# A hybrid block on eight cores: where the scan's result and its gate have channels on partitions, and where attention's last value products stand

## The chip, the cores and the metric
One Trainium2 chip, eight cores, one launch. Each core computes one of the eight sequences of the batch, so there is no traffic between cores. The metric is the device time of the slowest core in microseconds, the median over runs. A core has five engines with a queue of instructions each: TensorE (PE), VectorE (DVE), ScalarE (ACT), GpSimd (POOL) and SyncE (SP, which issues transfers). Everything below that stands in one queue runs in the order in which it is written.

## The reference
The input is 8 x 256 x 128. Four residual steps follow one another, each on the layer-normed rows:

```python
x = x + mamba(_layernorm(x))          # in_proj, causal conv of 4 taps, silu, scan, layer norm, gate, out_proj
x = x + ffn(_layernorm(x))            # one shared and eight routed experts, top 2, hidden 512
x = x + attention(_layernorm(x))      # 16 heads of 8 channels, latent q/kv, causal softmax
x = x + ffn(_layernorm(x))            # the same experts again
```

What the change touches in the first step is its end, and in the third its end:

```python
h = A_bar * h + dt_t[..., None, None] * B_t[:, :, None, :] * x_t[..., None]
y_t = jnp.einsum('bhpn,bhn->bhp', h, C_t) + D[None, :, None] * x_t
...
y = _layernorm(y, ln_w, ln_b)         # over the 256 channels of a row
y = y * jax.nn.silu(z)
output = y @ out_proj_w.T
...
attn = jax.nn.softmax(scores + causal, axis=-1)
ctx = jnp.einsum('bhqk,bhkd->bhqd', attn, v_c)
```

## The kernel before, in words
A core holds its 256 rows as two tiles of 128 (C = 2), the 256 inner channels of the scan as two blocks of 128 (KI = 2), and four heads of 64 channels (NH = 4). PSUM is one tensor `PS` of eight banks of 512 numbers per partition. All synchronisation is by semaphores written out by hand, and the order within each engine is the order of the calls: `mamba_pe`, `moe_pe(0)`, `attn_pe`, `moe_pe(1)` on PE, and functions of like names on the others. No scheduler reorders anything.

**The scan's end.** The scan is done as a masked product. DVE makes the decays `dec` with running scans (L1263, L1264) and weighs them with the products of B and C into `mix`, one head after the other (L1269). PE first adds the skip term (L819), then multiplies `mix` with `xdt`; the result `y` has rows on partitions: tile 0 in bank 0, tile 1 in bank 1 (L824, L828, L829, 64 columns each). DVE takes mean and variance of each row (L1281, L1283), and subtracts the mean and multiplies by the gate `z_act` in one operation (L1285). The product is turned on PE (L857), copied out of PSUM (ACT L550 for tile 0, DVE L1288 for tile 1), and multiplied with the output weights `wo_w` (L863). The part of the norm's bias takes a path of its own: the gate is turned (L842), copied (L546), and multiplied with `wo_b` (L849). DVE adds this bias part to the residual (L1324), then the output times the reciprocal standard deviation `yrs` (L1329), takes the statistics for the next layer norm (L1334, L1338) and normalises (L1214) once ACT has the roots (L500, L502). The rows are turned again (L904) and the experts begin (L913).

POOL meanwhile works through the expert weights: it subtracts the rounded high part of each from the raw one (L359), the high part coming from ACT (L507, `round_high`) or POOL (L355). POOL's other task there is to scale output weights (L410). SP issues the experts' loads, each behind a semaphore of this stage (L319 to L335).

**The experts.** PE streams 18 units of 12 products of 256 columns; ACT rounds (L576, L577), DVE takes the rests `h_lo` (L1364) and sums the gated experts in `acc` (L1415, L1420). Gates go to memory and come back spread over partitions.

**Attention's end.** `values(g)` multiplies the probabilities of head group g with its values, four heads in four strips of 32 partitions of one bank (L1121). Each group is copied out (`o_t`: ACT L665 for groups 0 and 3, DVE L1562 for 1 and 2), turned (L1182 for groups 0 and 1, L1192 for 2 and 3), divided by its sums (L1547, L1551) and added to the residual X (L1558), in two halves. Then come the statistics (L1207) and, on PE, idle products that keep it busy (L732) around the turning of X (L738).

## Time and profile before

| | us |
|---|---|
| median of 3 runs (114.03 to 114.69) | 114.04 |
| the profiled execution | 114.11 |
| span of its slowest core, core 6 | 112.4 |
| spans of the eight cores | 111.0 to 112.4 |
| PE busy in the span | 105.3 (94%) |
| DVE busy | 80.0 (71%) |
| ACT busy | 77.9 (69%) |
| POOL busy | 51.8 (46%) |

The span runs from a core's first to its last instruction; what lies around it is 1.7 us. The page's row of the granted TensorE clock is full in all 40 slices. The chain that ended last lies 72% on PE, 9% on DVE, 7% on ACT and 6% in transfers. PE's largest share of it is the experts. Between 18 and 28 us (the scan's end) and between 76 and 83 us (attention's end) it goes back and forth between PE, DVE and ACT.

### The profile page before, as it was taken

What the parts mean: (1) busy time and instruction counts of PE and PEld (TensorE: products, weight loads), DVE (VectorE), ACT (ScalarE), POOL (GpSimd) and SP (SyncE); (2) the same over time, 40 slices, a digit from 0 to 9 for tenths busy, and PEclk for the clock granted to TensorE, in tenths of its full rate; (3) what the DMA queues carried; (4) which work ended last, traced back from release to release, by engine and by line L of the source; (5) the groups of instructions that cost most, each with busy time, mean ns of one, the idle gap of its engine ahead of it and who ended that gap; (6) DMA issues with size and microseconds to landing.
All of it is one profiled execution on the core that took longest, in us unless ns stands there. A gap on an engine that the chain in (4) does not pass through costs nothing.

```text
span 112.4 us, 2347 instructions; the slowest of 8 cores (111.0 to 112.4 us)
## 1 busy us (share of the span) xinstructions
PE 105.3 (94%) x812; PEld 87.4 (78%) x812; DVE 80.0 (71%) x228; ACT 77.9 (69%) x176; POOL 51.8 (46%) x76
## 2 busy tenths in 40 slices
PE   5999999999999999899998999999889999999990
PEld 2268779886999999799784646665459999999980
DVE  2456499778288548999766799914664895897782
ACT  1554744538979999987457997873187987777730
POOL 6179202999999989999901465460000000000000
PEclk9999999999999999999999999999999999999999
DMA  1860029984584045000000000000000002700001
GB/s 43 126 222 0 0 61 407 262 242 156 187 203 182 0 141 233 3 0 6 0 0 0 3 0 6 0 0 0 6 0 0 0 3 106 276 0 0 0 0 47
DMA packets 3083, 8.20 MB, mean 73 GB/s; under 512 B 608, under 2 KB 1280, under 8 KB 3072
## 3 DMA queue, kind: packets, MB, share of 16 engines
q1 hardware_dynamic: 2768, 7.86, 22.0%
q10 hardware_dynamic: 304, 0.20, 1.0%
q8 instruction: 6, 0.10, 0.4%
q14 instruction: 5, 0.04, 0.1%
HBM read 7.91 MB, written 0.15 MB: 72 GB/s over the span
## 4 chain that ended last, share of the span: by engine, by line
PE 72%; DVE 9%; ACT 7%; DMA 6%; issue 3%; POOL 0%; DVEq 0%; ACTq 0%; POOLq 0%
PE PS L732 8%; PE PS L947 7%; PE PS L913 6%; PE PS L948 6%; PE PS L918 6%; PE PS L949 6%; PE PS L914 6%; DMA gates_b<-gates_d 4%; PE PS L1121 2%; DMA gates_d<-gates_t 2%; PE PS L1011 2%; PE PS L760 2%; PE PS L1086 2%; DVE acc L1420 1%; PE PS L781 1%
## 5 line engine op out<-in xcount | busy, mean ns | idle before, releaser
L1364 DVE TENSOR_TENSOR h_lo<-PS,h_hi 128x512 fp32r<-128x512 f32 x34 | 23.1, 686 | 9.2 <-ACT PS L577 8.9
L359 POOL TENSOR_TENSOR w_lo<-raw,w_hi 128x512 fp32r<-128x512 f32 x18 | 22.9, 1287 | 8.5 <-ACT w_hi L507 7.8
L576 ACT ACTIVATE h_hi<-PS 128x512 fp32r<-128x512 f32 (+1 forms) x38 | 22.2, 584 | 4.7 <-PE PS L918 4.7
L947 PE MATMUL PS<-h_hi,w_hi 128*128 128x256 f32 x72 | 20.5, 285 | 0.5 <-DVE h_lo L1364 0.5
L913 PE MATMUL PS<-XH,w_hi 128*128 128x256 f32 x72 | 20.4, 284 | 0.4 <-DVE XH L1356 0.4
L577 ACT ACTIVATE PS<-PS 128x512 f32<-128x512 f32 x34 | 20.6, 606 | 0.0
L918 PE MATMUL PS<-XL,w_hi 128*128 128x256 f32 x72 | 20.3, 282 | 0.0
L949 PE MATMUL PS<-h_lo,w_hi 128*128 128x256 f32 x72 | 20.1, 279 | 0.0
L948 PE MATMUL PS<-h_hi,w_lo 128*128 128x256 f32 x72 | 20.1, 279 | 0.0
L914 PE MATMUL PS<-XH,w_lo 128*128 128x256 f32 x72 | 20.0, 279 | 0.0
L947 PEld LDWEIGHTS PS<-h_hi,w_hi 128*128 128x128 f32 x72 | 13.5, 188 | 0.9 <-DVE h_lo L1364 0.7
L913 PEld LDWEIGHTS PS<-XH,w_hi 128*128 128x128 f32 x72 | 13.5, 188 | 0.6 <-DVE XH L1356 0.6
L732 PE MATMUL PS<-still 128*128 128x512 bf16 (+1 forms) x43 | 12.8, 439 | 1.3 <-DVE still L1291 1.3
L918 PEld LDWEIGHTS PS<-XL,w_hi 128*128 128x128 f32 x72 | 13.5, 188 | 0.0
L914 PEld LDWEIGHTS PS<-XH,w_lo 128*128 128x128 f32 x72 | 13.5, 188 | 0.0
L948 PEld LDWEIGHTS PS<-h_hi,w_lo 128*128 128x128 f32 x72 | 13.5, 188 | 0.0
L949 PEld LDWEIGHTS PS<-h_lo,w_hi 128*128 128x128 f32 x72 | 13.5, 188 | 0.0
L732 PEld LDWEIGHTS PS<-still 128*128 128x128 bf16 x43 | 4.5, 111 | 6.0 <-issue 2.2
L507 ACT CAST w_hi<-raw 128x512 fp32r<-128x512 f32 x12 | 7.3, 626 | 1.5 <-DMA raw<-moe_w 1.5
L1420 DVE TENSOR_TENSOR acc<-acc,gy 128x256 f32<-128x256 f32 x14 | 7.3, 524 | 0.1
L1415 DVE TENSOR_TENSOR gy<-gates_b,PS 128x256 f32<-128x256 f32 x14 | 5.8, 414 | 1.4 <-DMA gates_b<-gates_d 0.9
L495 ACT ACT_TABLE_LOAD x3 | 3.8, 1283 | 2.3 <-issue 2.3
(240 smaller groups left out, 202.9 us busy)
## 6 DMA issues: line engine op xcount, KB each, us to landing
raw<-moe_w SPq DMA_DIRECT2D x9, 512.0 KB, 4.7
gates_b<-gates_d SPq DMA_DIRECT2D x2, 768.0 KB, 6.1
mamba_s<-mamba_w SPq DMA_DIRECT2D x1, 662.0 KB, 5.8
gates_b<-gates_d SPq DMA_DIRECT2D x2, 256.0 KB, 4.5
w_gate_s<-gate_in_w SPq DMA_DIRECT2D x1, 128.0 KB, 4.6
front_s<-front_w SPq DMA_DIRECT2D x1, 67.0 KB, 3.0
front_s<-front_w ACTq DMA_DIRECT2D x1, 67.0 KB, 4.9
X<-x SPq DMA_DIRECT2D x1, 64.0 KB, 2.3
```

What stands on the lines that cost most here:

```text
L359: pool.tensor_tensor(w_lo[:, k, part, :], raw[:, k, part, :], w_hi[:, k, part, :].bitcast(F32), ALU.subtract).then_inc(s_w_lo, 1)
L576: act.activation(h_hi[:, n % RING, cols], PS[:, n % RING, cols], ACT.Silu)
L577: act.activation(whole(n, cols), PS[:, n % RING, cols], ACT.Silu).then_inc(m_hi[m], 1)
L732: pe.matmul(PS[:, bank, 0:cols], still[:, 0:P], still[:, 0:cols], start=True, stop=True)
L913: pe.matmul(o, hi, XH[:, :], start=True, stop=False)
L914: pe.matmul(o, lo, XH[:, :], start=False, stop=False)
L918: return pe.matmul(o, hi, XL[:, :], start=False, stop=True)
L947: pe.matmul(o, hi, a_hi, start=h == 0 and i == 0, stop=False)
L948: pe.matmul(o, lo, a_hi, start=False, stop=False)
L949: mm = pe.matmul(o, hi, a_lo, start=False, stop=h == 1 and i == 1)
L1364: dve.tensor_tensor(h_lo[:, n % RING, cols], whole(n, cols), h_hi[:, n % RING, cols].bitcast(F32), ALU.subtract).then_inc(m_lo[m], 1)
L1420: dve.tensor_tensor(acc[:, :], acc[:, :], gy[:, e % 2, :], ALU.add).then_inc(m_acc[m], 1)
```

## The change
Three things are rearranged.

1. The scan's result has channels on partitions. `scan_rows(k)` computes block k of `y` as 128 channels by 256 rows in bank k: the two heads of the block take the partitions 0 to 63 and 64 to 127 of the same bank, `xdt` is the stationary operand with 64 columns, and `mix` streams with 256 and 128 columns. The skip term is two products of 256 columns in place of four of 128. ACT copies each block to `y_t`; PE turns the copy back to rows, for the statistics alone.
2. The gate is computed with channels on partitions at once, so it isn't turned. DVE multiplies the unnormalised result in PSUM by the gate (`gate(k)`), which is already the stationary operand of the output product. The mean is taken off afterwards: `gate_alone(c, k)` multiplies the gate with `-wo_w` and `wo_b` side by side (256 columns), DVE scales the first half by the row's mean (`mean_part`), adds the output product (`less_mean`), and adds it times `yrs` to X (`add_output`). POOL scales six blocks of output weights in place of four. The rounding of expert 1's second part on ACT stands behind the two new copies.
3. In attention `values(3)` stands ahead of all turnings and uses bank 7, so it waits for DVE's copy of group 1. The eight turnings go to the banks 0 to 3. Reciprocal, division and addition are done once for all groups.

PE, from the skip products to the tiny attention products (`ident` turns; `wo_b`, `wo_w`, `wo_z` are the scaled output weights). Before:

```order
L819 MATMUL PS<-skip_d,xs_t 128x128 [waits s_skip]
L819 MATMUL PS<-skip_d,xs_t 128x128 x3
L824 MATMUL PS<-xdt,mix 128x64 [waits s_mix]
L828 MATMUL PS<-xdt,mix 128x64
L829 MATMUL PS<-xdt,mix 128x64
...
L842 MATMUL PS<-ident,z_act 128x128 x2
L857 MATMUL PS<-ident,gated 128x128 [waits s_gated]
...
L849 MATMUL PS<-wo_b,z_t 128x128 [waits s_zt,s_wo]
...
L863 MATMUL PS<-wo_w,g_t 128x128 [waits s_gt]
```

and after:

```order
L819 MATMUL PS<-xs_t,skip_d 128x256 [waits s_skip]
L819 MATMUL PS<-xs_t,skip_d 128x256
L823 MATMUL PS<-wo_z,z_act 128x256 [waits s_wo,s_mix]
L823 MATMUL PS<-wo_z,z_act 128x256
L833 MATMUL PS<-mix,xdt 64x256 [waits s_mix]
L833 MATMUL PS<-mix,xdt 64x256
L836 MATMUL PS<-mix,xdt 64x128 x2
...
L842 MATMUL PS<-ident,y_t 128x128 [waits s_yc]
L842 MATMUL PS<-ident,y_t 128x128
L823 MATMUL PS<-wo_z,z_act 128x256
...
L848 MATMUL PS<-wo_w,gated 128x128 [waits s_wo,s_gated]
```

(The group of L833 and L836 comes twice, once for each channel block, and so does the pair of turnings with a gate product behind it.) The twelve products of 64 columns became four of 256 and four of 128 on half the partitions, and between them and the output products stand turnings of a copy of `y` instead of turnings of the gated rows.

DVE, the same place, in the changed kernel (before it was statistics, moments and gating of tile 0, then of tile 1, a copy, and the additions):

```order
L1275 TENSOR_TENSOR gated<-PS,z_act 128x256 [waits s_yc]
L1270 TENSOR_TENSOR X<-X,PS 128x128 [waits s_ob_ps]
L1275 TENSOR_TENSOR gated<-PS,z_act 128x256 [waits s_yc]
L1282 BN_STATS yst<-PS 128x6 [waits s_yr_ps] x2
L1285 BN_AGGR ymv<-yst 128x2 [waits s_yst]
L1270 TENSOR_TENSOR X<-X,PS 128x128 [waits s_ob_ps]
L1285 BN_AGGR ymv<-yst 128x2 [waits s_yst]
L1322 TENSOR_SCALAR y_mean<-PS,ymv 128x128 [waits s_ymv] x2
L1328 TENSOR_TENSOR PS<-y_mean,PS 128x128 [waits s_o_ps,s_mean] x2
L1333 SCALAR_TENSOR_TENSOR X<-PS,yrs,X 128x128 [waits s_xb,s_less,s_yrs]
L1333 SCALAR_TENSOR_TENSOR X<-PS,yrs,X 128x128 [waits s_xb,s_less]
```

The statistics now stand behind both gatings, and four operations of 128 columns (`y_mean` and the sum with it) are new between the moments and the residual.

DVE at attention's end (`o_t` copies values out, `den` holds reciprocal sums, `o_r` the divided rows). Before:

```order
L1562 COPY o_t<-PS 128x256 [waits s_pv]
L1547 RECIPROCAL den<-PS 128x16 [waits s_or]
L1551 TENSOR_TENSOR o_r<-PS,den 128x128 [waits s_div]
L1558 TENSOR_TENSOR X<-X,o_r 128x2x64 [waits s_x2,s_div]
L1562 COPY o_t<-PS 128x256 [waits s_pv]
L1547 RECIPROCAL den<-PS 128x16 [waits s_or]
L1551 TENSOR_TENSOR o_r<-PS,den 128x128 [waits s_div]
L1558 TENSOR_TENSOR X<-X,o_r 128x2x64 [waits s_x2,s_div]
```

and after:

```order
L1547 CAST q_t<-PS 128x256 [waits s_q2_ps]
L1551 COPY o_t<-PS 128x256 [waits s_pv] x2
L1557 RECIPROCAL den<-PS 128x32 [waits s_or]
L1559 TENSOR_TENSOR o_r<-PS,den 128x256 [waits s_div]
L1564 TENSOR_TENSOR X<-X,o_r 128x2x2x64 [waits s_x2,s_div]
```

Nothing stands between the two copies any more, and the three operations behind them have twice the elements.

The core of the diff:

```diff
-                for c in range(C):
-                    first = TAPS - 1 + c * P
-                    mm = pe.matmul(PS[:, 4, c * DI:(c + 1) * DI], xn_t[:, first:first + P], w_gate_s[:, :],
+                for k in range(KI):
+                    mm = pe.matmul(PS[:, 4, k * T:(k + 1) * T], w_gate_s[:, k * P:(k + 1) * P], xn_t[:, TAPS - 1:],
...
+                def gate_alone(c, k):
+                    mm = pe.matmul(PS[:, 4 + c, 0:2 * D], z_act[:, k, rows(c)], wo_z[:, k, :, :].rearrange("p a n -> p (a n)"),
+                                   start=k == 0, stop=k == KI - 1)
...
+                def scan_rows(k):
+                    pe.wait_ge(s_mix, 2 * (k + 1))
+                    for i in range(2):
+                        own = slice((2 * k + i) * HP, (2 * k + i + 1) * HP)
+                        pe.matmul(PS[lanes[i], k, 0:T], xdt[:, 0, own], mix[:, 2 * k + i, 0:T], start=False, stop=False)
+                    for i in range(2):
+                        own = slice((2 * k + i) * HP, (2 * k + i + 1) * HP)
+                        mm = pe.matmul(PS[lanes[i], k, P:T], xdt[:, 1, own], mix[:, 2 * k + i, T:DEC], start=False, stop=True)
+                    mm.then_inc(s_y_ps, 1)
+                def turned_scan(k):
+                    pe.wait_ge(s_yc, k + 1)
+                    for c in range(C):
+                        mm = pe.transpose(PS[:, 2 + c, k * P:(k + 1) * P], y_t[:, k, rows(c)], eye)
+                        if k == KI - 1:
+                            mm.then_inc(s_yr_ps, 1)
+                def output(c):
                     for k in range(KI):
+                        mm = pe.matmul(PS[:, 6 + c, 0:D], gated[:, k, rows(c)], wo_w[:, k, :], start=k == 0, stop=k == KI - 1)
...
+                gate_alone(0, 0)
+                gate_alone(0, 1)
+                scan_rows(0)
+                scan_rows(1)
+                turned_scan(0)
+                gate_alone(1, 0)
+                turned_scan(1)
+                gate_alone(1, 1)
+                pe.wait_ge(s_gated, KI)
+                pe.wait_ge(s_wo, 3 * KI)
                 output(0)
-                norm_biases(1)
                 output(1)
+                pe.wait_ge(s_yst, C)
...
                 values(2)
+                pe.wait_ge(s_ot_d, 1)
+                values(3)
...
-                values(NG - 1)
...
-                        mm = pe.transpose(PS[:, 4 + c, (g - 2) * P:(g - 1) * P], o_t[:, g, rows(c)], eye)
+                        mm = pe.transpose(PS[:, 2 + c, (g - 2) * P:(g - 1) * P], o_t[:, g, rows(c)], eye)
...
-                dve.wait_ge(s_gt_ps, C)
-                dve.tensor_copy(g_t[:, 1, :], PS[:, 3, 0:DI]).then_inc(s_gt_d, 1)
...
+                def mean_part(c):
+                    dve.wait_ge(s_ymv, c + 1)
+                    dve.tensor_scalar(y_mean[:, c, :], PS[:, 4 + c, 0:D], ymv[:, c, 0:1], None, ALU.mult).then_inc(s_mean, 1)
+                def less_mean(c):
+                    dve.wait_ge(s_mean, c + 1)
+                    dve.wait_ge(s_o_ps, c + 1)
+                    dve.tensor_tensor(PS[:, 6 + c, D:2 * D], y_mean[:, c, :], PS[:, 6 + c, 0:D], ALU.add).then_inc(s_less, 1)
```

## Rows read from the trace of the kernel before

**Rows 1.** Span and granted clock of the slowest of the eight cores.

```profile
core 6: 112.4 us, clock 1.000
```

**Rows 2.** Chain that ended last, core 6: start, length, what; a two-product piece.

```profile
15.80 0.87 PE PS L781 x4
```

**Rows 3.** Timeline, core 6: start, length, engine, line, operation, count, idle before.

```profile
18.11 0.97 PEld L819 LDWEIGHTS PS<-skip_d,xs_t 128*128 128x128 f32 x8
...
19.00 0.30 PEld L824 LDWEIGHTS PS<-xdt,mix 128*128 128x128 f32 x2
...
19.02 4.97 POOL L359 TENSOR_TENSOR w_lo<-raw,w_hi 128x512 fp32r<-128x512 f32 x4 [7.20 <-ACT w_hi L507]
19.05 1.46 DVE L1269 TENSOR_TENSOR mix<-dec,PS 128x384 f32<-128x384 f32 x3
...
20.39 0.61 PE L824 MATMUL PS<-xdt,mix 128*128 128x64 f32 x4
...
21.04 0.43 DVE L1281 BATCH_NORM_STATS2 yst<-PS 128x6 f32<-128x256 f32 x1 [0.54 <-PE PS L824]
...
22.16 0.37 ACT L546 COPY z_t<-PS 128x256 f32<-128x256 f32 x1 [1.30 <-PE PS L842]
...
25.86 0.20 ACT L500 ACTIVATE ln_lg<-ln_mv 128x1 f32<-128x1 f32 x1
...
25.96 0.18 DVE L1338 BATCH_NORM_AGGREGATE ln_mv<-ln_st 128x2 f32<-128x6 f32 x1
...
26.30 0.67 DVE L1214 SCALAR_TENSOR_TENSOR xn<-X,ln_mv,PS 128x128 f32<-128x128 f32 x2
```

**Rows 4.** DVE groups between 14 and 28 us: count, busy, mean ns, idle.

```profile
L1269 DVE TENSOR_TENSOR mix<-dec,PS 128x384 f32<-128x384 f32 x4 | 2.0, 538 | 0.0
...
L1281 DVE BATCH_NORM_STATS2 yst<-PS 128x6 f32<-128x256 f32 x2 | 0.9, 428 | 0.5 <-PE PS L824 0.5
...
L1329 DVE SCALAR_TENSOR_TENSOR X<-PS,yrs,X 128x128 f32<-128x128 f32 x2 | 0.7, 344 | 0.1
...
L1324 DVE TENSOR_TENSOR X<-X,PS 128x128 f32<-128x128 f32 x2 | 0.6, 278 | 0.0
```

**Rows 5.** Timeline of attention's end, core 6.

```profile
75.62 1.24 PEld L1121 LDWEIGHTS PS<-probs,v_pad 128*32 128x32 f32 x32 [0.23 <-issue]
...
76.55 0.42 DVE L1562 COPY o_t<-PS 128x256 f32<-128x256 f32 x1 [2.37 <-PE PS L1121]
77.09 0.42 PEld L1182 LDWEIGHTS PS<-ident,o_t 128*128 128x128 f32 x4 [0.23 <-issue]
...
77.68 0.59 PEld L1121 LDWEIGHTS PS<-probs,v_pad 128*32 128x32 f32 x16 [0.17 <-issue]
...
78.61 0.37 ACT L665 COPY o_t<-PS 128x256 f32<-128x256 f32 x1 [1.93 <-PE PS L1121]
...
79.09 0.42 PEld L1192 LDWEIGHTS PS<-ident,o_t 128*128 128x128 f32 x4 [0.82 <-DVE o_t L1562]
...
79.79 0.26 DVE L1547 RECIPROCAL den<-PS 128x16 f32<-128x16 f32 x1 [0.75 <-PE PS L1192]
...
80.73 0.29 DVE L1207 BATCH_NORM_STATS2 ln_st<-X 128x6 f32<-128x128 f32 x1
```

**Rows 6.** DVE groups of the second expert stage, 82 us to the end.

```profile
L1415 DVE TENSOR_TENSOR gy<-gates_b,PS 128x256 f32<-128x256 f32 x7 | 2.9, 419 | 1.0 <-PE PS L949 0.6 <-DMA gates_b<-gates_d 0.5
L1420 DVE TENSOR_TENSOR acc<-acc,gy 128x256 f32<-128x256 f32 x7 | 2.9, 416 | 0.0
```

**Rows 7.** Timeline of the first expert stage, core 6, DVE and POOL.

```profile
43.70 1.30 POOL L359 TENSOR_TENSOR w_lo<-raw,w_hi 128x512 fp32r<-128x512 f32 x1 [0.21 <-ACT w_hi L507]
...
43.73 1.55 DVE L1420 TENSOR_TENSOR acc<-acc,gy 128x256 f32<-128x256 f32 x1
```

**Rows 8.** What PE waited for, core 6, one entry: total, times, longest.

```profile
PE PS L947 <- DVE h_lo L1364: 0.5, 1, 0.5
```

**Rows 9.** Timeline of core 3, the same addition.

```profile
43.16 0.91 DVE L1420 TENSOR_TENSOR acc<-acc,gy 128x256 f32<-128x256 f32 x1
```

More of the change, by code:

```diff
@@ L327, in _ @@
             expert(4)
[L328 removed]
+            sp.wait_ge(s_gated, KI)
             expert(5)
@@ L539, in mamba_act, with scanned @@
                     act.copy(c_t[:, k, :], PS[:, (1, 7)[k], 0:T]).then_inc(s_bct, 1)
-                for k in range(EARLY):
-                    for part in range(2):
-                        round_high(k, part)
-                def turned_gate(c):
-                    act.wait_ge(s_zt_ps, c + 1)
-                    act.copy(z_t[:, c, :], PS[:, 5 + c, 0:DI]).then_inc(s_zt, 1)
-                turned_gate(0)
-                act.wait_ge(s_gt_ps, 1)
-                act.copy(g_t[:, 0, :], PS[:, 2, 0:DI]).then_inc(s_gt, 1)
-                turned_gate(1)
+                def scanned(k):
+                    act.wait_ge(s_y_ps, k + 1)
+                    act.copy(y_t[:, k, :], PS[:, k, 0:T]).then_inc(s_yc, 1)
+                round_high(0, 0)
+                round_high(0, 1)
+                round_high(1, 0)
+                for k in range(KI):
+                    scanned(k)
+                round_high(1, 1)
                 act.wait_ge(s_ymv, C)
@@ L762, in mamba_pe @@
                 pe.wait_ge(s_gw, 16)
-                for c in range(C):
-                    first = TAPS - 1 + c * P
-                    mm = pe.matmul(PS[:, 4, c * DI:(c + 1) * DI], xn_t[:, first:first + P], w_gate_s[:, :],
+                for k in range(KI):
+                    mm = pe.matmul(PS[:, 4, k * T:(k + 1) * T], w_gate_s[:, k * P:(k + 1) * P], xn_t[:, TAPS - 1:],
                                    start=True, stop=True)
@@ L816, in mamba_pe @@
                 pe.wait_ge(s_skip, KI)
-                for c in range(C):
-                    for k in range(KI):
-                        pe.matmul(PS[:, c, k * P:(k + 1) * P], xs_t[:, k, rows(c)], skip_d[:, k, :], start=k == 0, stop=False)
-                def y_first(h):
-                    pe.wait_ge(s_mix, h + 1)
-                    own = slice(h * HP, (h + 1) * HP)
-                    return pe.matmul(PS[:, 0, own], mix[:, h, 0:P], xdt[:, 0, own], start=False, stop=h == NH - 1)
-                def y_second(h):
-                    own = slice(h * HP, (h + 1) * HP)
-                    pe.matmul(PS[:, 1, own], mix[:, h, P:T], xdt[:, 0, own], start=False, stop=False)
-                    return pe.matmul(PS[:, 1, own], mix[:, h, T:DEC], xdt[:, 1, own], start=False, stop=h == NH - 1)
@@ L860, in output @@
-                def output(c):
-                    pe.wait_ge((s_gt, s_gt_d)[c], 1)
-                    for k in range(KI):
-                        mm = pe.matmul(PS[:, 5 + c, 0:D], g_t[:, c, k * P:(k + 1) * P], wo_w[:, k, :],
-                                       start=k == 0, stop=k == KI - 1)
+                for k in range(KI):
+                    pe.matmul(PS[:, k, 0:T], skip_d[:, k, :], xs_t[:, k, :], start=True, stop=False)
+                def gate_alone(c, k):
+                    mm = pe.matmul(PS[:, 4 + c, 0:2 * D], z_act[:, k, rows(c)], wo_z[:, k, :, :].rearrange("p a n -> p (a n)"),
+                                   start=k == 0, stop=k == KI - 1)
+                    if k == KI - 1:
+                        mm.then_inc(s_ob_ps, 1)
@@ L1338, in row_moments @@
                     dve.bn_aggr(ln_mv[:, c, :], ln_st[:, c, :]).then_inc(s_mv, 1)
-                add_bias(0)
+                mean_part(0)
+                mean_part(1)
+                less_mean(0)
+                less_mean(1)
+                dve.wait_ge(s_yrs, 1)
                 add_output(0)
-                add_bias(1)
+                add_output(1)
                 row_stats(0)
-                add_output(1)
+                row_stats(1)
                 row_moments(0)
-                row_stats(1)
                 row_moments(1)
@@ L1564, in attn_dve @@
                 values_out(1)
-                sums(0)
-                divided(0)
-                added(0)
                 values_out(2)
-                sums(1)
-                divided(1)
-                added(1)
+                row_values = PS[:, 0:2 * C, 0:2 * P].rearrange("p t (h e) -> p t h e", e=SLOT)
+                dve.wait_ge(s_or, 2)
+                dve.reciprocal(den[:, :, :], row_values[:, :, :, HD]).then_inc(s_div, 1)
+                dve.wait_ge(s_div, 1)
+                dve.tensor_tensor(o_r[:, :, :, :], row_values[:, :, :, 0:HD],
+                                  den[:, :, :].unsqueeze(3).broadcast_to((P, 2 * C, H // 2, HD)), ALU.mult).then_inc(s_div, 1)
+                dve.wait_ge(s_div, 2)
+                dve.wait_ge(s_x2, 1)
+                own = X[:, :, :].rearrange("p c (a n) -> p a c n", a=2)
+                dve.tensor_tensor(own, own, o_r[:, :, :, :].rearrange("p (a c) h e -> p a c (h e)", a=2),
+                                  ALU.add).then_inc(s_ox, 2)
                 dve.wait_ge(s_ox, 2)
```

103 lines of the change are left out of this document (34 added, 69 removed).

## The prediction
> **What bounds the kernel now.** I first read the spans and the clock of each core: core 6 is the slowest at 112.4 us, its granted clock is full [rows 1], so PE runs at 2.4 GHz all through and nothing that follows rests on the clock. The profiled execution took 114.11 us, 1.7 us more than that span; the median of three runs is 114.04. The chain of waits then tells where time can be won. Most of it is PE streaming experts, which the change doesn't touch. But at the scan's end and at attention's end no engine is full: the work passes from one to the next, and each hand-over counts. There the timeline must be followed operation by operation. The question at both places is when the following experts can start, so I carry one clock through the changed order and compare it with a mark of before: `xn` complete at the scan's end, and the first statistics (L1207) at attention's end.
>
> **Rates used.** A full-precision product of 256 columns takes 0.87 / 2 = 0.435 us [rows 2]; one of 128 columns half, about 0.22; a turning of 128 columns 0.11 (four weight loads in 0.42 [rows 5]). A result can be read some 0.16 us after the next product has started: L824's last four end at 20.39 + 0.61 = 21.00 and DVE starts at 21.04 [rows 3]. DVE operations with nothing between them overlap: three weighings take 1.46 us, not 3 x 0.538 [rows 3, 4], so each starts 0.08 before its predecessor ends. One that needs its predecessor's result starts 0.03 after it.
>
> **Scan's end, PE.** Up to the skip products nothing moves. Four skip products of 128 columns become two of 256: their loads stood from 18.11, the next ones from 19.00 [rows 3], 0.89 us, and 2 x 0.435 = 0.87 is the same. Then `gate_alone(0, 0)` and `(0, 1)` take 0.87, from 19.10 to 19.97. They are new ahead of the scan, but not free: heads 0 and 1 are weighed by 19.6, two thirds into L1269's three that end at 20.51 [rows 3]. PE is thus about 0.4 us late for `scan_rows(0)`.
>
> What two heads in two strips of 64 partitions cost, the trace of before doesn't show. If they run side by side, a block costs 0.435 + 0.22 = 0.65; if one after the other, 1.30. The nearest row is attention's: there each group is four strips of 32, 256 and then 128 columns, and 32 loads take 1.24 us for two groups, about 0.65 for one [rows 5]. That is the time of a single strip, so four run side by side, and I take 0.65 for two. Between the strips' work and ordinary products loads pause: strips to turnings, the next load is 1.47 us after the first where 1.30 were streamed [rows 5]. I take 0.12 of PE's time for each of the two changes of shape, between nothing and the 0.23 of that row.
>
> So `scan_rows(0)` runs from 20.10 to 20.75, `scan_rows(1)`, whose heads are ready at 20.51, to 21.40. Readable: 20.91 and 21.56. ACT copies each block in 0.37 (as L546 [rows 3]): 20.95 to 21.32 and 21.60 to 21.97. PE turns block 0 from 21.52 to 21.74, does `gate_alone(1, 0)` to 22.17, and turns block 1, for which the copy is ready, from 22.17. Tile 0's rows are readable at about 22.48. Meanwhile DVE gates block 0 (0.42, as L1415 [rows 6], from 21.38), adds the bias (0.28), and gates block 1 until 22.44. The statistics start at 22.52. Before they started at 21.04 [rows 3]: **1.5 us later**.
>
> **Scan's end, DVE.** What followed there took 26.14 - 21.04 = 5.1 us to the last moment of the new X [rows 3]. Now: statistics 0.43 twice, moments, second bias, moments; `mean_part` twice (nearest is L1329, 128 columns with a scalar, 0.344), `less_mean` twice (0.28 by L1324; that it writes PSUM I price at nothing), `add_output` twice, statistics twice (0.29), moments twice [rows 4]. With the overlap of 0.08 and the waits of 0.03 the starts come to 0, 0.35, 0.70, 0.80, 1.00, 1.10, 1.36, 1.62, 1.83, 2.04, 2.30, 2.56, 2.76, 2.96, 3.07, and the last ends at 3.25. PE is done with both outputs by 23.9, 1.3 us behind the start, so `less_mean` at 1.62 finds them; ACT's root is ready at about 1.75, before `add_output` at 2.04. The end is 22.52 + 3.25 = 25.77, against 26.14. The round trip (turn, copy, multiply, add) of 5.1 us falls to 3.25, but it starts 1.5 later: 0.37 is won.
>
> ACT gives back some of it. Its four small operations (L500, L502) began at 25.86, before the last moments were there at 26.14, and `xn` was complete 1.11 us behind their start, at 26.30 + 0.67 = 26.97 [rows 3]. Now they begin when the first moments end, at 25.70, and `xn` is complete at 26.81: **0.16 us** earlier.
>
> Costs at nothing here: POOL's two more scalings lie in its idle 7.20 us before 19.02 [rows 3], and PE doesn't ask for them before 19.1. The rounding of expert 1's second part now stands behind ACT's copies, at 22.0 to 22.6; POOL takes 4.97 / 4 = 1.24 us for each part from 19.02 [rows 3] and comes to it at 22.7. If ACT were 0.2 us later still, POOL would wait for it, and every subtraction behind it would shift. SP's load of expert 5 goes out one microsecond earlier, and shares the queue with expert 4's.
>
> **Attention's end.** `values(3)` follows `values(2)` without a change of shape. It waits for the copy of group 1, which ends at 76.97 [rows 5]; the loads of `values(2)` end at 76.86, so it starts at about 77.05 in place of 77.68. The first turnings' loads follow 0.82 later, as 0.59 and the 0.23 pause [rows 5]: 77.87. DVE, free between, copies group 2 (0.42, when its products end near 77.1) by 77.6; ACT copies group 3 0.93 after its loads begin (77.68 to 78.61 [rows 5]), from 77.98 to 78.35, while the seventh turning comes at 78.53. So all eight turnings run through. Four turnings take 0.70 from the first load to the reciprocal (79.09 to 79.79 [rows 5]), eight 0.70 + 0.44 = 1.14: the reciprocal starts at 79.01, **0.78 earlier**.
>
> Against that the three DVE operations behind it double. They took 80.73 - 79.79 = 0.94 [rows 5]. The reciprocal of 32 in place of 16: between 0.26 and 0.35, I take 0.30; the other two 0.42 each (L1415 with PSUM, L1420 without [rows 6]). With gaps 1.26: 0.32 is given back. **0.46 is won.** The idle products behind still end before the turning of X needs PE.
>
> **Sum.** 0.16 + 0.46 = 0.62; 114.11 - 0.62 = 113.49, and from the median of 114.04, which is 0.07 below, **113.4 us**.
>
> **A rule against it.** Loads before and after the strips stand still for 0.23 us [rows 5]. The Trainium skill ("TensorEngine Tiling (Array Packing)", Tiling Modes, Key Properties) says that a change of tiling mode drains TensorE. The scan's end had no such change between skip and output; it gets two. By the rule with a whole 0.23 each, the scan's end would win nothing (0.16 - 0.22), and the time be 113.6; without any, 0.40 and 113.2. The trace agrees with the pause; its cost on the path is what I halve.
>
> **Rivals.**
> 1. *The strips of 64 run one after the other.* Each block then costs 1.30, and as turning, copy and statistics hang on it, both 0.65 come late: 1.30 - 0.62 = 0.68 slower, **114.8**. It decides as soon as a block takes 0.31 longer than I say. For it: no row has 64-wide strips. Against: four strips of 32 cost the time of one. Chance 0.08.
> 2. *DVE and POOL fall on each other differently.* In the first expert stage the addition of two SBUF operands takes 1.55 us where POOL's subtraction starts 0.03 before it [rows 7], and 0.42 where POOL is idle [rows 6]; PE loses 0.5 us [rows 8]. On core 3 it takes 0.91 [rows 9], and PE there waits for nothing. A stage that starts 0.16 earlier can meet POOL in another phase: the 0.5 goes (**112.9**), or PE waits another 0.5 (**113.9**). The Trainium skill ("SBUF — State Buffer", SBUF: two separate sides) calls the port pair of the two an exclusive lock; the trace agrees by the 1.55. The new DVE operations all read PSUM and meet no such wait. Chance 0.15, halves each way.
> 3. *Only one place pays.* If attention's gain holds but the added hand-overs (a copy, two shapes) eat the scan's and 0.2 more, 113.7; if it is the scan's alone, 113.9. Chance 0.12.
> 4. *The scan's end wins more.* PE's lateness there is all queue: with shape changes free and the statistics at 22.1, bounded only by head 3 at 20.51, 0.6 is won there, and 1.06 in all, **113.0**; with attention's reciprocal at its cheap end **112.8**. Chance 0.12.
>
> **Numbers.** The forecast has 0.53. Its own range is 113.1 to 113.8. The range that leaves out no more than 2 in 10 reaches to the cases at 112.9 and 113.9 and part of the slow one: 112.7 to 114.4. A change of 1% is 1.14 us, about what a measurement here tells from none: faster than 112.90 needs rival 4's end or the lock resolved on top of the forecast, 0.16; slower than 115.18 needs serial strips and another stall, 0.06; within 0.78.
>
> **What the changed profile would show.** Loads of L833 and L836 together 0.65 per block, the first from 20.1; statistics L1282 at 22.5, 1.5 later than before; moments of X done at 25.8; the first experts' product about 0.16 earlier; L1110's loads without a break through three groups; the reciprocal 0.8 earlier, with 0.3 us or less; the next statistics 0.46 earlier; PE's wait for `h_lo` still 0.5. A block of 1.3 us, a pause in the eight turnings, or an expert stage of another length would prove a step wrong.

## The result and the profile after

The changed kernel takes **113.45 us** (median of 15 runs, the lowest 113.16), the kernel before in the same session 114.19: a ratio of **0.9939**, 95% interval 0.9924 to 0.9955, so 0.7 us faster with an interval of 0.5 to 0.9. Forecast were 113.4 us and "within 1%". (In some runs the cores of a die show a granted clock of 0.83; the comparisons leave these runs out, and where an experiment's profile has such cores, the others are read and named.)

The spans, one row for each core, of which the slowest and one of the fastest:

```profile
core 0: 110.8 us, clock 1.000
...
core 7: 111.7 us, clock 1.000
```

They answer to [rows 1]: the slowest core went from 112.4 to 111.7, at full clock. But a core's span also holds the wait for its first weights: at the skip products the cores stood up to 1.4 us apart in before and 0.6 in after. So from here on the two kernels are compared by distances on one core from that core's own first skip load (L819), and averaged over the cores:

| from the first skip load to | before | after | predicted |
|---|---|---|---|
| first statistics of y | 2.93 | 4.40 | 4.41 |
| xn complete | 8.86 | 8.54 | 8.70 |
| first expert product | 9.78 | 9.41 | 9.62 |
| end of DVE's work | 92.27 | 91.61 | 91.65 |

The second distance chain begins at the first load of the value products of groups 1 and 2:

| from that load to | before | after | predicted |
|---|---|---|---|
| (from the first expert product to it) | 47.75 | 47.80 | 47.75 |
| last or only reciprocal | 4.16 | 3.33 | 3.39 |
| first statistics of the new X | 5.10 | 4.69 | 4.65 |
| first product of the second experts | 7.60 | 7.19 | 7.14 |

The scan's end in the timeline of after, core 0, whose first skip load stands at 17.28 (columns as in [rows 3]):

```profile
18.22 1.45 DVE L1259 TENSOR_TENSOR mix<-dec,PS 128x384 f32<-128x384 f32 x3
...
19.20 0.20 PEld L833 LDWEIGHTS PS<-mix,xdt 128*64 128x64 f32 x4 [0.33 <-DVE mix L1259]
19.21 0.65 PE L833 MATMUL PS<-mix,xdt 128*64 128x256 f32 x4
...
19.91 0.60 PE L833 MATMUL PS<-mix,xdt 128*64 128x256 f32 x4
20.12 0.37 ACT L546 COPY y_t<-PS 128x256 f32<-128x256 f32 x1
...
20.53 0.42 DVE L1275 TENSOR_TENSOR gated<-PS,z_act 128x256 f32<-128x256 f32 x1 [0.85 <-ACT y_t L546]
20.66 0.20 PEld L842 LDWEIGHTS PS<-ident,y_t 128*128 128x128 f32 x2 [0.17 <-ACT y_t L546]
...
21.68 0.76 DVE L1282 BATCH_NORM_STATS2 yst<-PS 128x6 f32<-128x256 f32 x2
...
22.70 0.58 DVE L1322 TENSOR_SCALAR y_mean<-PS,ymv 128x128 f32<-128x128 f32 x2
...
23.19 0.48 DVE L1328 TENSOR_TENSOR PS<-y_mean,PS 128x128 f32<-128x128 f32 x2
...
23.59 0.61 DVE L1333 SCALAR_TENSOR_TENSOR X<-PS,yrs,X 128x128 f32<-128x128 f32 x2
...
24.50 0.30 DVE L1342 BATCH_NORM_AGGREGATE ln_mv<-ln_st 128x2 f32<-128x6 f32 x2
...
24.70 0.20 ACT L503 ACTIVATE ln_lg<-ln_mv 128x1 f32<-128x1 f32 x1 [0.85 <-DVE ln_mv L1342]
...
25.14 0.68 DVE L1204 SCALAR_TENSOR_TENSOR xn<-X,ln_mv,PS 128x128 f32<-128x128 f32 x2 [0.30 <-ACT PS L505]
```

Three things are to be seen against [rows 3]. The blocks of two strips follow each other after 0.70 us (19.21 and 19.91). The statistics stand 4.40 behind the first skip load. And from their start DVE has no gap any more until the moments are complete at 24.80: 3.12 us of operations, where before 5.10 passed.

Attention's end, core 7 (the load row stands at 75.13, answering to the first of [rows 5]):

```profile
75.13 1.24 PEld L1110 LDWEIGHTS PS<-probs,v_pad 128*32 128x32 f32 x32 [0.23 <-issue]
...
76.53 0.59 PEld L1110 LDWEIGHTS PS<-probs,v_pad 128*32 128x32 f32 x16 [0.17 <-DVE o_t L1551]
...
77.32 0.42 PEld L1173 LDWEIGHTS PS<-ident,o_t 128*128 128x128 f32 x4 [0.20 <-issue]
...
77.46 0.37 ACT L667 COPY o_t<-PS 128x256 f32<-128x256 f32 x1 [1.28 <-PE PS L1110]
77.71 0.47 PEld L1182 LDWEIGHTS PS<-ident,o_t 128*128 128x128 f32 x4
...
78.45 0.36 DVE L1557 RECIPROCAL den<-PS 128x32 f32<-128x32 f32 x1 [1.32 <-PE PS L1182]
78.84 0.42 DVE L1559 TENSOR_TENSOR o_r<-PS,den 128x256 f32<-128x256 f32 x1
79.36 0.43 DVE L1564 TENSOR_TENSOR X<-X,o_r 128x256 f32<-128x256 f32 x1
```

All eight turnings run through (their loads from 77.32 to 78.18), and one reciprocal starts 0.7 us behind the first load of the last four. From it to the statistics at 79.82 it is 1.37 us.

The stage between, where the prediction left a stall of 0.5 us in place, core 4:

```profile
42.52 1.30 POOL L359 TENSOR_TENSOR w_lo<-raw,w_hi 128x512 fp32r<-128x512 f32 x1 [0.23 <-ACT w_hi L510]
42.55 1.55 DVE L1427 TENSOR_TENSOR acc<-acc,gy 128x256 f32<-128x256 f32 x1
...
45.09 0.39 PE L936 MATMUL PS<-h_hi,w_hi 128*128 128x256 f32 x1 [0.59 <-DVE h_lo L1371]
```

It is the picture of [rows 7, 8], with POOL again 0.03 us ahead and the addition at 1.55. Not on all cores: the first addition of `gy` to `acc` took 1.53 to 1.55 on five cores before and 1.50 to 1.55 on four after, and 0.69 to 1.05 and 0.41 to 1.41 on the others, depending on when the gates landed. On all sixteen but the one with 0.41, where DVE came first, it ends 0.27 to 0.30 us behind the end of POOL's subtraction. The stage as a whole is 47.7 to 47.8 us long on fifteen of the sixteen, whatever that addition took; on the sixteenth, the one with 0.41, it is 48.1.

### The profile page after: what moved, and what is told of

It is laid out like the page before. It is cut to its first block, busy times and chain, and to the rows that moved or that the text cites. A ratio compares the mean times of both kernels' runs of the same rounds, so it can differ in the third digit from the quotient of the medians.

```text
span 111.7 us, 2318 instructions; the slowest of 8 cores (110.8 to 111.7 us)
## 1 busy us (share of the span) xinstructions
PE 104.2 (93%) x796; PEld 86.2 (77%) x796; DVE 78.9 (71%) x228; ACT 77.8 (70%) x175; POOL 52.4 (47%) x78
## 4 chain that ended last, share of the span: by engine, by line
PE 70%; DVE 10%; ACT 7%; DMA 7%; issue 3%; POOL 0%; DVEq 0%; ACTq 0%; POOLq 0%
PE PS L734 7%; PE PS L936 7%; PE PS L902 6%; PE PS L938 6%; PE PS L937 6%; PE PS L907 6%; PE PS L903 6%; DMA gates_b<-gates_d 4%; DMA gates_d<-gates_t 3%; PE PS L1110 3%; PE PS L1000 2%; PE PS L762 2%; PE PS L1075 2%; DVE acc L1427 1%; DVE h_lo L1371 1%
```

## The experiments

**The two halves of the change, each alone.** The first keeps attention as it was (`values(NG - 1)` behind the first turnings, three DVE operations for each half), the second keeps the scan's end as it was.

```diff
 # mam_only, against after
-                pe.wait_ge(s_ot_d, 1)
-                values(3)
 ...
+                values(NG - 1)
 ...
+                sums(0)
+                divided(0)
+                added(0)
 ...
+                sums(1)
+                divided(1)
+                added(1)
```

> Only the scan's part of the change; attention's end as before. If both places pay what the changed trace shows, the first expert product stands 9.41 us behind the first skip load as in the changed kernel (9.78 before), the stretch from the first value products' loads to the next experts stays at 7.60 us, and the time falls by about 0.35 us (ratio 0.997). Rival, the gain is attention's and the scan's part only shifts waits: 9.7 or more and ratio 1.000. Second rival, the shift makes VectorE meet GpSimd otherwise: the stretch from expert product to expert product changes by 0.2 or more against before on most cores, not only on some.

> Only attention's part of the change; the scan's end as before (9.78 us). If both places pay what the changed trace shows: from the loads of groups 1 and 2 to the next experts 7.18 us in place of 7.60, time lower by about 0.42 us (ratio 0.996). Together with the scan's part alone it should make the whole, 0.9939. Rival, attention's gain is lost behind it, in the second expert stage, where four cores of the changed kernel ran 0.19 us longer: ratio 0.998 or more, and that stretch longer on most cores.

Measured: 113.69 against 114.14 us (ratio 0.9963, interval 0.9943 to 0.9983) and 113.89 (0.9971, 0.9948 to 0.9993). In the traces the scan's half alone has its first expert product at 9.41 and `xn` at 8.54, exactly as after; attention's distances are those of before. Attention's half alone has 9.79 and 3.33, 4.69, 7.19. So the two gains, 0.37 and 0.41 us, are independent, and neither disturbs the other's place. That only one place pays (rival 3) is out.

**Do two strips of 64 run side by side?** The same products, but each strip's 256 and 128 columns issued one strip after the other:

```diff
                     for i in range(2):
                         own = slice((2 * k + i) * HP, (2 * k + i + 1) * HP)
                         pe.matmul(PS[lanes[i], k, 0:T], xdt[:, 0, own], mix[:, 2 * k + i, 0:T], start=False, stop=False)
-                    for i in range(2):
-                        own = slice((2 * k + i) * HP, (2 * k + i + 1) * HP)
                         mm = pe.matmul(PS[lanes[i], k, P:T], xdt[:, 1, own], mix[:, 2 * k + i, T:DEC], start=False, stop=True)
```

> The changed kernel with each block's strip products issued strip by strip (256 and 128 columns of the lower half, then of the upper) where the changed one alternates. If strips overlap only between neighbours of different strips, a block of 0.70 us becomes 0.9 to 1.1, the first statistics of the scan come 0.4 to 0.8 later than 4.40 behind the first skip load. If the two halves queue freely and run side by side whatever the order, nothing moves (4.40). If they never overlapped (the block's 0.70 being a matter of 64 columns costing half), nothing moves either, but then a block is made of eight equal steps.

Measured: 113.71 us in one run (before 114.14). Core 2:

```profile
19.47 0.66 PE L833 MATMUL PS<-mix,xdt 128*64 128x256 f32 x4
...
20.17 0.65 PE L833 MATMUL PS<-mix,xdt 128*64 128x256 f32 x4
...
21.99 0.76 DVE L1281 BATCH_NORM_STATS2 yst<-PS 128x6 f32<-128x256 f32 x2
```

The pitch of a block is again 0.70, and the statistics stand 4.45 behind the skip loads in place of 4.40. Two strips done one after the other would need 2 x 0.65 = 1.30, whatever the order of issue. They overlap, and what the order moves is 0.05. A last reading, that a product of 64 columns costs half and the strips still take turns, falls by the changed kernel's own trace. Core 0, the last gate product and the first product of each strip:

```profile
18.90 0.38 PE L823 MATMUL PS<-wo_z,z_act 128*128 128x256 f32 x1
19.21 0.44 PE L833 MATMUL PS<-mix,xdt 128*64 128x256 f32 x2
```

The two strips' products, 0.43 long each, lie together in 0.44, and the next pair starts 0.27 later. Rival 1 (114.8) is out.

**Is PE's queue what holds the scan?** The two gate products of tile 0 stand behind the scan's rows:

```diff
-                gate_alone(0, 0)
-                gate_alone(0, 1)
                 scan_rows(0)
                 scan_rows(1)
+                gate_alone(0, 0)
                 turned_scan(0)
+                gate_alone(0, 1)
+                turned_scan(1)
                 gate_alone(1, 0)
-                turned_scan(1)
                 gate_alone(1, 1)
```

> The changed kernel with the two blocks of the scan ahead of all four gate products, which follow between and behind the turnings. My prediction's fourth rival held that TensorE's lateness (two gate products, 0.87 us, ahead of the scan) costs up to 0.4 us at the statistics: then they come at 4.0 behind the first skip load in place of 4.40. The other theory: the last head's weighing bounds the second block anyway (it starts within 0.1 us of it in the changed trace), so the statistics move by 0.1 us at most, and the outputs come later by the gate products that are behind: no gain or a small loss at the first expert product (9.41 to 9.6).

Measured: 114.12 us, no gain over before is left. Core 2 (its skip loads at 17.45):

```profile
19.06 0.65 PE L833 MATMUL PS<-mix,xdt 128*64 128x256 f32 x4 [0.48 <-DVE mix L1259]
...
19.90 0.20 PEld L833 LDWEIGHTS PS<-mix,xdt 128*64 128x64 f32 x4 [0.21 <-DVE mix L1259]
...
20.70 0.30 PEld L823 LDWEIGHTS PS<-wo_z,z_act 128*128 128x128 f32 x2 [0.17 <-issue]
...
22.09 0.29 DVE L1270 TENSOR_TENSOR X<-X,PS 128x128 f32<-128x128 f32 x1 [1.29 <-PE PS L823]
22.30 0.42 DVE L1275 TENSOR_TENSOR gated<-PS,z_act 128x256 f32<-128x256 f32 x1
```

PE started the rows 0.3 us earlier, then waited for `mix`, so the second block came only about 0.15 earlier. Rival 4 wanted the statistics 0.4 earlier with PE's lateness gone; as they hang on the second block, it doesn't hold. (The 0.15 itself was not cashed in by any order that was run.) And a wait that neither I nor any rival had seen appeared: DVE's bias addition stands in its order between the two gatings, its bias comes with the gate products, and DVE sat 1.29 us before it with the second gating behind. The statistics came at 5.18, 0.78 later than in after, and everything with them. Not all of it is DVE's wait: with gate products now ahead of them, PE's second turnings came 0.35 later too, and would have put the statistics at 4.75; the other 0.43 is the wait. The gate products in front of the scan aren't a cost of the change but what feeds DVE's queue.

**Attention: order or merging?** First the merged operations, but `values(3)` behind the first turnings as before; then the order of after, but three operations for each half; then reciprocals and divisions in halves with one addition.

```diff
 # merge_only
-                pe.wait_ge(s_ot_d, 1)
-                values(3)
 ...
                 mm.then_inc(s_or, 1)
+                values(3)
 # ahead_halves (ahead_one_add: added(half) once, over both halves)
+                for half in range(2):
+                    sums(half)
+                    divided(half)
+                    added(half)
```

> The changed kernel with the last group's value products behind the first four turnings, as before the change; reciprocal, division and addition stay merged. If the gain is the order's and the merging costs: from the loads of groups 1 and 2 to the last reciprocal 4.0 us (3.32 changed, 4.17 before; VectorE's copy of group 2 is no longer late, so a little under before), and the three operations 1.37, so the next statistics at about 5.35 in place of 5.11 before: slower than before by 0.2. If the merging itself pays, they come at less than 5.11.

> The changed kernel with the order kept (all value products ahead) and reciprocal, division and addition in two halves as before. The first half can run while TensorE turns groups 2 and 3, but on VectorE six operations stand in a row: 0.94 each half, the first starting 0.44 us before the last turning is readable. By the trace's prices the next statistics come at 3.32 - 0.44 + 1.88 = 4.76 behind the first loads, against 4.69 in the changed kernel: merging is worth 0.07. Rival: the first half is hidden whole, then 3.32 + 0.94 = 4.26 and merging costs 0.4.

> As the one before, but only reciprocal and division in halves, and one addition. Reciprocal and division of the first half (0.62) start 0.44 before the last turning is readable, those of the second half follow, then one addition of 0.43 with its gap: 3.32 - 0.44 + 1.24 + 0.45 = 4.57 behind the first loads, 0.12 earlier than the changed kernel's 4.69. If the halves pay as predicted the first product of the second experts comes 0.12 earlier too.

Read are cores 6 and 7 of the first and 0 to 3 of the second; the third left no core that can be compared, and its edit comes back below. Distance from the value loads to the statistics: before 5.10, merging alone **5.25**, the order alone **4.65**, both (after) 4.69. So moving the value products ahead gives 0.45 by itself, and merging costs: 0.15 in the old order, where it makes the first half wait for the second, and 0.04 in the new one.

**The scan's middle operations.** In the first, ACT copies the gate product to SBUF, in a gap it has, DVE's bias addition waits for that copy, and DVE does `mean_part` and `less_mean` as one operation for each tile. In the second everything is as after, but the sum goes to SBUF, so that the addition that makes the new X (L1333) reads two tiles from SBUF and none from PSUM.

```diff
 # mean_by_act
+                    act.copy(y_mean[:, c, :], PS[:, 4 + c, 0:D]).then_inc(s_mean, 1)
...
-                    dve.tensor_tensor(PS[:, 6 + c, D:2 * D], y_mean[:, c, :], PS[:, 6 + c, 0:D], ALU.add).then_inc(s_less, 1)
+                    dve.scalar_tensor_tensor(PS[:, 6 + c, D:2 * D], y_mean[:, c, :], ymv[:, c, 0:1], PS[:, 6 + c, 0:D],
+                                             ALU.mult, ALU.add).then_inc(s_less, 1)
...
-                mean_part(0)
-                mean_part(1)
 # sum_in_sbuf
-                    dve.tensor_tensor(PS[:, 6 + c, D:2 * D], y_mean[:, c, :], PS[:, 6 + c, 0:D], ALU.add).then_inc(s_less, 1)
+                    dve.tensor_tensor(y_mean[:, c, :], y_mean[:, c, :], PS[:, 6 + c, 0:D], ALU.add).then_inc(s_less, 1)
...
-                    dve.scalar_tensor_tensor(X[:, c, :], PS[:, 6 + c, D:2 * D], yrs[:, c:c + 1], X[:, c, :],
+                    dve.scalar_tensor_tensor(X[:, c, :], y_mean[:, c, :], yrs[:, c:c + 1], X[:, c, :],
```

> The changed kernel with the gate's product with the negative weights copied out of PSUM by ScalarE ahead of time, so that VectorE scales it by the mean and adds the output in one operation per tile instead of two (one of the operands may be in PSUM, not both). If VectorE's row of operations between moments and X bounds the scan's end, 0.58 us of scaling go, until the output products bind (readable 1.4 us behind the first statistics): the last moments 0.2 us earlier (7.35 behind the first skip load in place of 7.55) and the first expert product at 9.2 in place of 9.41. If TensorE's outputs bind already, nothing moves. Rival: ScalarE's two copies make y's copies late; then the first statistics move from 4.40.

> The changed kernel with the sum of mean part and output written to SBUF, so that the addition to X has both operands in SBUF while GpSimd subtracts weights. If the two engines exclude each other there as in the expert stage, one of the two additions (0.34 us) takes up to 1.5 us on some cores and the first expert product comes up to 1.2 us later than 9.41 behind the first skip load, differently from core to core. If not, nothing moves by more than 0.05.

With the copy on ACT (cores 0 to 5) `xn` is complete at 8.40 in place of 8.54 and the first expert product at 9.27: 0.14 more. The sum in SBUF takes **117.01 us** in its one run, 2.8 above the kernel before and about 3.6 above the changed kernel, which it edits. Core 6:

```profile
23.76 1.61 DVE L1333 SCALAR_TENSOR_TENSOR X<-y_mean,yrs,X 128x128 f32<-128x128 f32 x2
...
23.82 1.41 POOL L359 TENSOR_TENSOR w_lo<-raw,w_hi 128x512 fp32r<-128x512 f32 x1
...
25.43 0.44 PE L740 MATMUL PS<-ident,X 128*128 128x128 f32 x2 [1.66 <-DVE X L1333]
```

The pair that took 0.61 takes 1.61. The first addition started 0.06 ahead of POOL's subtraction, which then took 1.41 where it takes 1.27; the second waited for it and ended at 25.37, 0.14 behind POOL's end at 25.23. That one wait of 1 us isn't all. PE stood 1.66 us for X, and then its clock fell. In the windows of core 6 (columns: busy us and count of PE, PEld, DVE, ACT, POOL, then granted clock, DMA share, GB/s):

```profile
24.00:26.00 2.00, 0.57 (x5) 0.37 (x6) 2.00 (x7) 0.14 (x2) 1.92 (x3) 0.97 0.84 262
26.00:28.00 2.00, 2.00 (x6) 0.80 (x6) 0.69 (x3) 1.92 (x6) 1.92 (x3) 0.50 0.08 33
...
34.00:36.00 2.00, 2.00 (x12) 2.00 (x11) 1.83 (x9) 1.72 (x5) 0.83 (x1) 0.50 0.70 227
36.00:38.00 2.00, 2.00 (x18) 2.00 (x18) 1.23 (x7) 1.87 (x5) 0.78 (x1) 0.97 0.44 119
```

0.50 is 1.2 GHz: from 28 to 36 us PE did 10 to 12 products in two microseconds where in after it does 18 to 20. In after, where PE on this core had 1.52 us of work from 24 to 26, the clock stayed at 1.00. The stretch at 0.50 was shorter on the other cores, the shortest some 3 us. On the average of the cores the first expert product came 2.0 us later than in after (the expectation had 1.2 at most), and on the seven cores where the low clock reached into the stage behind it, that took 0.9 to 2.0 more. DVE's end is 3.0 later than in after on the average.

**The lock in the first expert stage.** The gated output of an expert goes to the unused half of its own PSUM bank, so that the addition to `acc` reads one tile of SBUF and one of PSUM; PE takes the bank again when the addition is done:

```diff
-                        pe.wait_ge(m_gated[m], e - len(DOWN_BANKS) + 1)
+                        pe.wait_ge(m_acc[m], e - len(DOWN_BANKS) + 1)
...
-                    dve.tensor_tensor(gy[:, e % 2, :], gates_b[:, e - 1, :], o, ALU.mult).then_inc(m_gated[m], 1)
+                    dve.tensor_tensor(PS[:, down_bank(e), T:2 * T], gates_b[:, e - 1, :], o, ALU.mult).then_inc(m_gated[m], 1)
...
-                    dve.tensor_tensor(acc[:, :], acc[:, :], gy[:, e % 2, :], ALU.add).then_inc(m_acc[m], 1)
+                    dve.tensor_tensor(acc[:, :], acc[:, :], PS[:, down_bank(e), T:2 * T], ALU.add).then_inc(m_acc[m], 1)
```

> The changed kernel, but each gated expert (gates times result) is written back to the free half of its own PSUM bank instead of SBUF, so that VectorE's addition to acc reads one operand of SBUF and one of PSUM; TensorE waits for the addition, not the gating, before it reuses the bank. If the additions that take 0.6 to 1.55 us in the first expert stage wait because both VectorE and GpSimd want SBUF (my second rival's mechanism, here tested directly), none takes over 0.45 us now, TensorE's wait for h_lo there (0.3 to 0.9 us) goes, and the stretch from first expert product to the loads of value groups 1 and 2 falls from 47.8 us to the 46.9 to 47.0 us that three single cores have shown: time lower by about 0.8 us against the changed kernel, ratio to before 0.987. If the long additions come from something else (the write of acc, the gates' transfer), the stretch stays at 47.7 or more and the ratio at 0.994.

Measured: 113.11 us (4 runs; 0.9879 of before, interval 0.983 to 0.9927). Core 5:

```profile
43.21 1.29 POOL L359 TENSOR_TENSOR w_lo<-raw,w_hi 128x512 fp32r<-128x512 f32 x1 [0.23 <-ACT w_hi L510]
43.25 0.41 DVE L1427 TENSOR_TENSOR acc<-acc,PS 128x256 f32<-128x256 f32 x1
```

With POOL again 0.04 ahead, the addition takes 0.41, and on six of eight cores PE waits for `h_lo` no more: the stage is 46.9 to 47.2 long, not 47.8. On the other two, cores 0 and 1, it is 47.9 and 48.4, and there the trace names another cause. Core 1:

```profile
43.93 0.43 DVE L1422 TENSOR_TENSOR PS<-gates_b,PS 128x256 f32<-128x256 f32 x1 [2.16 <-DMA gates_b<-gates_d]
...
45.01 0.39 PE L936 MATMUL PS<-h_hi,w_hi 128*128 128x256 f32 x1 [1.17 <-DVE h_lo L1371]
```

The gates, spread over all partitions by way of DRAM, landed late, and the rest `h_lo` stood behind the gating on DVE. It is an exposure that before and after have too (core 1 of after: first addition 0.41 long, 0.9 us of waiting); the longest of this kernel's four runs, 113.99, is the profiled one.

That the addition's length is a matter of who comes first, not of load, an unintended case shows. On core 5 of the kernel with ACT's copy, DVE was there 0.15 us ahead of POOL:

```profile
43.12 0.52 DVE L1428 TENSOR_TENSOR acc<-acc,gy 128x256 f32<-128x256 f32 x1
43.27 1.51 POOL L359 TENSOR_TENSOR w_lo<-raw,w_hi 128x512 fp32r<-128x512 f32 x1
```

There the addition took 0.52 (the subtraction before, which ended at 43.35, held it for the first tenth), POOL's next subtraction 1.51 in place of 1.29, PE waited for no `h_lo`, and the stage was 46.88 long. Cleaner is core 1 of after, where no earlier subtraction was left:

```profile
44.00 0.41 DVE L1427 TENSOR_TENSOR acc<-acc,gy 128x256 f32<-128x256 f32 x1
44.02 1.54 POOL L359 TENSOR_TENSOR w_lo<-raw,w_hi 128x512 fp32r<-128x512 f32 x1 [0.23 <-ACT w_hi L510]
```

Whoever starts second is held until the other ends: DVE at a price of 1.14 us (1.55 less 0.41), POOL of 0.22 to 0.25. The Trainium skill ("SBUF — State Buffer", SBUF: two separate sides) says that the port pair is locked by whichever starts first, a DVE operation with two SBUF inputs among them when GpSimd reads SBUF; by that rule and by these rows alike, a PSUM input takes DVE out of it.

**All that paid, together.** ACT's copy, reciprocals and divisions in halves with one addition, and the gated output in PSUM.

> The changed kernel with three edits together: ScalarE copies the gate's product ahead of time (0.14 us at the scan's end, seen alone: 9.27 in place of 9.41), the gated experts go to PSUM (0.8 us if the theory holds), and at attention's end reciprocal and division in halves with one addition (alone it ran only at the lower clock; the prices say next statistics 4.57 behind the loads in place of 4.69, and halves throughout gave 4.65). Sum: 0.14 + 0.8 + 0.12 = 1.06 us under the changed kernel, so about 112.4, ratio to before 0.985. If the PSUM theory falls, 0.26 under it, ratio 0.992.

Measured: **112.27 us** (6 runs, 111.94 to 112.55; 0.983 of before, interval 0.98 to 0.9859), the fastest of all. Beside POOL the additions take 0.41 on every core, on all eight the first expert stage is 46.9 to 47.0 long, the first expert product stands at 9.27 on six cores, and attention's statistics 4.51 behind the value loads (4.69 in after). On core 4 the halved operations read:

```profile
77.21 0.26 DVE L1564 RECIPROCAL den<-PS 128x16 f32<-128x16 f32 x1 [0.89 <-PE PS L1179]
...
77.71 0.24 DVE L1564 RECIPROCAL den<-PS 128x16 f32<-128x16 f32 x1
77.99 0.29 DVE L1568 TENSOR_TENSOR o_r<-PS,den 128x128 f32<-128x128 f32 x1
78.37 0.43 DVE L1577 TENSOR_TENSOR X<-X,o_r 128x256 f32<-128x256 f32 x1
```

The first half is divided while PE turns the second, and only the addition is left whole. From the first skip load to DVE's end it is 90.50 us, 1.1 less than after: 0.14 from ACT, 0.18 from attention, 0.88 from the lock, less 0.08 that two cores lost at the scan's end. There an expert's weights landed late and ACT's roundings with them, right ahead of the copies of `y`. Core 4, whose first skip load stands at 17.70:

```profile
19.30 1.14 ACT L510 CAST w_hi<-raw 128x512 fp32r<-128x512 f32 x2 [2.63 <-DMA raw<-moe_w]
...
20.51 0.62 ACT L510 CAST w_hi<-raw 128x512 fp32r<-128x512 f32 x1
21.04 0.64 ACT L546 COPY y_t<-PS 128x256 f32<-128x256 f32 x2
```

The first copy begins 3.34 behind the skip load, where after's began at 2.84 (20.12 less 17.28), and the statistics came 0.38 late. With `y` turned through ACT, a late transfer of weights has a way to the scan's end that the order before gave it less of (this comparison is argued from the order, not tried).

## Why the prediction was right, and where not

**The place and the mechanism held.** The gain came where the hand-overs are and nowhere else: 0.37 at the scan's end and 0.41 at attention's, 0.78 in all, of which 0.66 reached DVE's end. Forecast were 0.62. The whole was right to 0.1 us, but by terms that partly cancelled: the scan's end gave 0.21 more than forecast, attention's 0.05 less, and 0.12 that no term had was lost in the expert stages.

**Scan's end, PE: right.** Block pitch 0.70 (forecast 0.65), first statistics 4.40 behind the skip loads (4.41), so the chain through strips, copy, turnings and gating was sized well. The two changes of shape were priced at 0.12 each. The loads pause 0.33 us before the strips and 0.17 behind them, and the profile puts both down to a result (`mix`, `y_t`) that had come before: heads 0 and 1 were weighed by 18.75 (the first of the three from 18.22), 0.46 before the loads of 19.20, and DVE, which waited for the same copy of `y`, started 0.13 before the loads of 20.66. With the scan's rows first the loads behind the strips pause the same 0.17 with nothing waited for (20.70, `issue`). What it costs shows in the starts of PE's products: 0.31 from the last gate product to the first strip where gate products follow each other after 0.22, and 0.20 from the last strip product to the next where 0.11 is the step. So each change costs 0.09, and the second product behind it comes another 0.05 or more late, which is the 0.05 by which the first block's 0.70 exceeds the forecast 0.65. Together that is near what was forecast. With a whole 0.23 for each the statistics would have stood at 4.63; they stood at 4.40.

**Scan's end, DVE and ACT: the term was too small, 0.16 for 0.32.** The round trip took 3.12, not 3.25. The statistics, moments and bias additions up to the first `mean_part` took 1.02 (21.68 to 22.70), where I had spaced them to 1.10; the two `mean_part` 0.49 for 0.52, the two `less_mean` 0.40 for 0.42. The other 0.03 came from ACT, which starts 0.10 before the last moments' end, not 0.07. `xn` stood 1.12 behind ACT's start, as forecast from before. Then another 0.05 that had no term at all: from `xn` to the first expert product it is 0.87 in place of 0.92.

**Attention's end: both terms were too small, and the net a little too large.** The reciprocal came 0.83 earlier, not 0.78, as group 3's loads and the turnings each started a few hundredths sooner. The three merged operations took 1.37, not 1.26: the reciprocal of 32 took 0.36, just above my upper bound of 0.35, and 0.10 passed before the addition of X, where I had 0.03. Net 0.41 for 0.46. The experiments split this net another way: the order alone gives 0.45, and the merging takes back 0.04. The forecast took the larger operations as the price of the order, which they aren't: the order can be had with the halves kept.

**The stages between: right in sum, by luck of the cores.** "PE's wait for `h_lo` still 0.5": it was 0.56 on the mean of the cores, 0.44 before, and the stage 0.05 longer. Starting the stage 0.4 us earlier moved POOL's subtractions and DVE's additions together; what moved them against each other was the landing of gates and weights, core by core. (That this is why the phase kept is argued, not tried.) The lock of rival 2 is real, and its price was underrated: taken away whole it was 0.9 us of stage, not 0.5. The 0.5 of [rows 8] is counted from the modelled end of PE's product before; on core 4 of after the product waits 0.59 by that count, and its weights are loaded after 0.79:

```profile
45.09 0.19 PEld L936 LDWEIGHTS PS<-h_hi,w_hi 128*128 128x128 f32 x1 [0.79 <-DVE h_lo L1371]
```

And the prediction misread core 3, where the addition took 0.91 [rows 9]: PE did wait for `h_lo` there, 0.14 and 0.09 us, and the stage was no shorter (47.79).

**The last stage** lost 0.07: it is 27.12 or 27.30 long, core by core, in every kernel (27.30 on one core of eight before, on four after). It isn't explained by the late gates: before, core 3 waited 1.63 us for them and had 27.11. What chooses between the two stays open.

**Small slips in the prediction.** Heads 0 and 1 are weighed one third into the three weighings, not two thirds; the time of 19.6 is right. From the median of 114.04, rival 1 comes to 114.7, not 114.8, and the first case of rival 3 to 113.8, not 113.7. Nothing hangs on them.

## What to carry to other kernels

Where work is handed from engine to engine, carry a clock through the new order and count each engine's queue, as a product moved behind another may be what a third engine's next-but-one operation waits for (DVE stood 1.29 us here, and the statistics came 0.78 later). Merge operations only where their inputs come together; keep halves apart while the second half is still being made. Before an addition of two SBUF tiles on DVE is placed beside POOL's stream, see whether one of the two can stay in PSUM.

## What the runs showed that was not expected

- **Being second costs very differently.** DVE behind POOL by 0.03 us: 1.55 for 0.41. POOL behind DVE by 0.15: 1.51 for 1.29. A start moved by less than 0.2 us decided a stage of 46.9 or 47.7 us.
- **A wait of 1 us can cost 3.** In the kernel with the sum in SBUF, PE's idle 1.66 us was followed by a granted clock of 0.50 for three to ten microseconds, core by core, and DVE's end came 3.0 us later than in after on the average of the cores.
- **Strips of 64 lanes overlap in whatever order they are issued:** 0.70 us for a block of two strips with 256 and 128 columns each, both ways.
- **A change between strips and full products is cheap and steady:** PE's next product starts 0.09 us late, before the strips as behind them.
